# Where the second layernorm gets its input: a VectorE sum in SBUF in place of an accumulation in PSUM

## The chip, the cores and the metric

The kernel runs on all 8 NeuronCores of one Trainium2 chip. The batch of 64 samples is split, 8 to a core, and the cores don't talk to each other. Each core has TensorE (matrix products, which read SBUF and write PSUM), VectorE, ScalarE and GpSimd for the rest, and SyncE, which starts DMA transfers. Each engine runs its own list of instructions in order, and the engines meet only at semaphores. The metric is the device time of the slowest core in microseconds.

## The reference, cut to what matters

```python
x = _layernorm(x + _L0_gnn_ref(x, ...))   # attention over 256 edges      -> x1
x = _layernorm(x + _L1_gnn_ref(x, ...))   # 2 graph layers, then LSTMs    -> x2
x = _layernorm(x + _L2_gnn_ref(x, ...))   # (x + h) / 2 of 2 convolutions -> x3
x = _layernorm(x + _L3_gnn_ref(x, ...))   # masked attention              -> output
```

`_layernorm` takes the mean and the variance over the 128 features of a node and returns (x - m) / sqrt(v + 1e-5). In `_L1_gnn_ref` the values go through four LSTM sweeps over the nodes, with windows of 1, 2, 3 and 4 nodes: 10 steps in all. The change is about the second line: the sum x1 + h, with h the result of the last sweep, and the layernorm of that sum.

## The kernel before, in words

A core's 8 samples form two groups of four (g = 0 and 1). A tile is the 128 nodes by 128 features of one sample, in fp32. A group fills one PSUM bank (four tiles), and half a group (h = 0 and 1: two tiles) is the unit of work after the LSTM. `work_bank(g, h)` and `turn_bank(g, h)` are the four PSUM banks of a group.

**The LSTM.** `UNITS` lists 20 units (k, g), step k of group g, with the groups alternating, so that one group's products run while the other's gates are computed. For each unit TensorE computes four gates (`products`, L623), ScalarE takes their tanh (`gates`, L908), VectorE forms the cell state (`new_cell`, L1154 to L1159), ScalarE takes its tanh (L917), and VectorE writes the hidden state (`new_h`, L1169), which TensorE needs for the next step. The last three units are (9, 0), (8, 1) and (9, 1). The hidden states are stored with features on the partitions, and twice as large as the reference's (both sigmoids are computed through tanh), so a factor of 0.5 stands open.

**The second layernorm's input.** h has features on the partitions, and x1 has nodes there. The kernel before lets TensorE do the turn, the factor and the sum: `residual(g)` (L641) multiplies x1 by an identity into the work banks, and `with_h(g)` (L648) multiplies h by half an identity on top of it. The sum is then in PSUM. For group 0 this stands after unit (8, 1)'s products; for group 1 the residual stands behind the last unit's products, and `with_h(1)` waits for the last hidden state.

**The statistics and the normalised x2.** VectorE reads the sums: `bn_stats` for each tile, `bn_aggr` for the mean and the variance. For group 0 that is `moments_of` (L1116, L1119), placed between units (8, 1) and (9, 1), and GpSimd raises variance + eps to the power -0.5 (L404). For group 1 `x2_stats` and `collect` (L1204, L1210) follow the normalisation of group 0, and ScalarE computes the inverse roots as exp(-0.5 ln(v)) (`half_root`, L884 and L887), one half after the other. `new_x2(g, h)` (L1123) subtracts the mean and multiplies, two tiles a call.

**What follows.** TensorE's list has, after `with_h(1)`: `turn_and_spread` for the two halves of group 0 (L680, L681: a transpose of x2 and its product with the adjacency), bias rows (L685), `conv1` of the two halves (L691, L693), the second convolution, and later `turn_and_spread` of group 1. ScalarE's list has, after its last tanh: a table load, the copy of two weight products (`w3T`, L926), `keep_turned(0, 0)` (L933), `half_root(1, 1, 0)`, `keep_turned(0, 1)`, and so on. `conv1(0, 1)` on TensorE waits for `keep_turned(0, 1)`. `turn_and_spread(0, 1)` waits for the copy of `w3T`, whose source lies in the bank it writes. GpSimd also computes 3 * x2 (`three_x2`, L408), which the third layernorm's input needs.

Of the kernel before, what the change touches and what calls it, by code (L numbers as in the profile page):

```python
# [25 lines left out]
P = 128  # L26
# [19 lines left out]
def build(nc, B, E, HEADS, SKIPS, xt, xn, idx, w_q, early, late, lstm_w, lbias, row_bias, const, out):  # L46
# [16 lines left out]
    with ctx:  # L63
        def sb(name, shape, dt=F32):
            return ctx.enter_context(nc.sbuf_tensor(name, shape, dt))
# [8 lines left out]
        def sb_early(name, shape, dt=F32):  # L74
# [18 lines left out]


        ident = sb("ident", [P, P])
        half_ident = sb("half_ident", [P, P])
        ones = sb("ones", [P, P])
        warm = sb("warm", [P, P], BF16)
        eps_col = sb("eps_col", [P, 1])
# [73 lines left out]
            for n, at in zip(later, places + [None] * len(later))]  # L173
# [17 lines left out]
                 "row_ok sorted_ok ends_ok src_ok logadj_ok log_mm logrow_ok picked_ok one_mm one_ok reset_ok apad_ok q_mm qhi_ok qlo_ok "  # L191
                 "z_mm z_ok l_ok v_mm vhi_ok v_ok logit_mm diff_ok exp_ok ext_mm ext_ok total_mm vd_mm wv_ok y_mm y_ok r1_mm "
                 "x1_ok ax1_mm ax1_ok ax1v_ok h2v_ok maskhi_ok masklo_ok h1_mm h1_ok ah1_mm ah1_ok h2_mm h2_ok rs_mm rs_ok rsrows_ok w3_mm w3_ok "
                 "bias_ok half_ok lws_ok even3_ok even4_ok l_gate l_ig l_f l_cell l_tanh l_h r2_mm x2_ok turned_mm turned_ok "
                 "h1T_mm h1T_ok n2_mm n2_ok conv_mm x3v_ok x3p_ok x3T_mm x3T_ok q3_mm q3_ok v3_mm v3_ok sc_mm max_ok p_ok "
                 "pT_mm pT_ok zz_mm mv_ok root_ok shift_ok out_ok outp_ok outs_ok").split()
        S = {n: sem(n) for n in names}
# [9 lines left out]
        def half_number(g, h):  # L207
            return 2 * g + h + 1
# [16 lines left out]
        def tile(ap, b):  # L225
            return ap[:, b * P:(b + 1) * P]
# [102 lines left out]
        def _(pool):  # L329
# [50 lines left out]
            nc.gpsimd.tensor_scalar(reset[:, 1:E], step[:], RESET, None, ALU.mult).then_inc(S["reset_ok"], 1)  # L380
            pool.wait_ge(S["logrow_ok"], 1)
            nc.gpsimd.tensor_tensor(log_pick[:], log_row[:], dstT.bitcast(F32), ALU.mult).then_inc(S["picked_ok"], 1)
            nc.gpsimd.tensor_scalar(half_ident[:], ident[:], 0.5, None, ALU.mult).then_inc(S["half_ok"], 1)

            pool.wait_ge(S["maskhi_ok"], 1)
            nc.gpsimd.tensor_tensor(mask_lo[:], mask[:], mask_hi[:], ALU.subtract).then_inc(S["masklo_ok"], 1)
# [17 lines left out]
            nc.gpsimd.tensor_tensor(rstd[:, 1, 0, :], var_eps[:], mhalf[:], ALU.pow).then_inc(S["powered_ok"], 1)  # L404

            def three_x2(g, h):
                pool.wait_ge(S["x2_ok"], 2 * half_number(g, h))
                nc.gpsimd.tensor_scalar(one_half(x2_three[:, g, :], h), one_half(x2[:, g, :], h), 3.0, None,  # L408
                                        ALU.mult).then_inc(S["x2w_ok"], 1)

            def other_x3(g):
                pool.wait_ge(S["rstd_ok"], 4 + half_number(g, 1))
# [10 lines left out]
            three_x2(0, 0)  # L423
            three_x2(0, 1)
            three_x2(1, 0)
            three_x2(1, 1)
            other_x3(0)
            other_x3(1)
# [5 lines left out]
        def _(pe):  # L434
# [201 lines left out]
                w = width(k)  # L636
                products(k, g, sweep_mats(STEPS[k][0])[1] - 1, hid[:, g * w:(g + 1) * w], nth(k - 1, g), False, True)

            def residual(g):
                for h in range(2):  # L640
                    mm(work_bank(g, h)[:, 0:HALF], ident[:], one_half(x1[:, g, :], h), start=True, stop=False,  # L641
                       skip_group_check=True)

            def with_h(g):
                pe.wait_ge(S["l_h"], nth(LAST, g))
                for h in range(2):
                    for b in range(2):
                        m = mm(tile(work_bank(g, h), b), h_quads[:, g * GRP + 2 * h + b, :], half_ident[:],  # L648
                               start=False, stop=True, skip_group_check=True)
                    m.then_inc(S["r2_mm"], 1)  # L650

            pe.wait_ge(S["lws_ok"], SKIPS)
            pe.wait_ge(S["half_ok"], 1)
            for k, g in UNITS:
                p, s = STEPS[k][:2]
                before = 0 if p == 1 else nth(k - s - 1, g)
                if p == 1:
                    pe.wait_ge(S[("h2_ok", "h2v_ok")[g]], 1)
                if s:
                    hidden_part(k, g)  # L660
                else:
                    input_part(k, g, before)
                if not is_final(k):
                    input_part(k + 1, g, before)
                if (k, g) == UNITS[-2]:
                    residual(0)
                    with_h(0)
            residual(1)


            pe.wait_ge(S["s_late"], 16)
            mm(turn_bank(0, 1)[:, 0:P], wqT, wkT, start=True, stop=True)
# [2 lines left out]

            def turn_and_spread(g, h):
                for b in range(2):
                    pe.wait_ge(S["x2_ok"], 2 * half_number(g, h) + b - 1)
                    part = tile(one_half(x2[:, g, :], h), b)
                    nc.tensor.transpose(tile(turn_bank(g, h), b), part, ident[:])  # L680
                    m = mm(tile(turn_bank(g, h), 2 + b), part, adjT, start=True, stop=True)  # L681
                m.then_inc(S["turned_mm"], 1)
# [71 lines left out]
                m.then_inc(S["zz_mm"], 1)  # L754


            with_h(1)
            turn_and_spread(0, 0)
            pe.wait_ge(S["w3_ok"], 1)
            turn_and_spread(0, 1)  # L760
# [235 lines left out]
        def _(dve):  # L996
# [111 lines left out]

            def r2_tile(g):

                return lambda b: tile(work_bank(g, b // 2), b % 2)

            def moments_of(j, g, src):

# [30 lines left out]
            def new_cell(k, g):  # L1145
                w, cell = width(k), cell_of(k, g)
                i, gg, f = [gate_out(k, g, q) for q in (SLOT_I, SLOT_G, SLOT_F)] if STEPS[k][1] else \
                    [gate_out(k, g, q) for q in (SLOT_I, SLOT_G)] + [None]
                dve.wait_ge(S["l_ig"], nth(k, g))
                if STEPS[k][1] == 0:  # L1150
                    v.scalar_tensor_tensor(out=cell, in0=i, scalar=1.0, in1=gg,  # L1151
                                           op0=ALU.add, op1=ALU.mult).then_inc(S["l_cell"], 1)
                    return
                v.scalar_tensor_tensor(out=input_gated[:, g, 0:w], in0=i, scalar=1.0, in1=gg,  # L1154
                                       op0=ALU.add, op1=ALU.mult)
                dve.wait_ge(S["l_f"], nth_with_f(k, g))
# [35 lines left out]

            for unit in UNITS:
                new_cell(*unit)
                new_h(*unit)
                if unit == UNITS[-2]:
                    dve.wait_ge(S["r2_mm"], 2)
                    moments_of(1, 0, r2_tile(0))
                    dve.wait_ge(S["mv_ok"], G + 1)
                    v.tensor_scalar(var_eps[:], moments[:, 1, 0, :, 1], LN_EPS, None, ALU.add).then_inc(S["var_ok"], 1)  # L1200
# [15 lines left out]
                return own[0]  # L1216

            def x2_stats(h):
                dve.wait_ge(S["r2_mm"], 2 + half_number(0, h))
                return marked(stats_of(1, 1, h, r2_tile(1)))  # L1220

            def new_x2(g, h):
                if g == 0:
                    dve.wait_ge(S["powered_ok"], 1)
                else:
                    dve.wait_ge(S["rstd_ok"], 2 + half_number(0, h))
                for b in range(2 * h, 2 * h + 2):
                    normalise_tile(1, g, b, r2_tile(g), x2[:, g, :]).then_inc(S["x2_ok"], 1)
# [57 lines left out]
            collect(1, 1, 0, s10)  # L1286
            collect(1, 1, 1, s11)
            new_x2(1, 0)
            new_x2(1, 1)
            keep_n2(0, 0)  # L1290
            keep_n2(0, 1)
            s00 = conv_stats(0, 0)
# [112 lines left out]
```

## Time and profile before

| | |
|---|---|
| median of 3 runs | 114.56 us (114.2 to 115.09) |
| the profiled execution | 114.39 us |
| its span on the slowest core, core 6 | 112.7 us (all cores: 111.6 to 112.7) |
| TensorE products, weight loads | 101.5 us (90% of the span), 84.4 us (75%) |
| VectorE | 69.3 us (61%) |
| ScalarE | 68.2 us (61%) |
| GpSimd | 23.7 us (21%) |

The busy shares are averages over stages with different limits. What matters here is the stretch from 78 to 92 us, where the LSTM ends and the second layernorm and the convolutions begin; the last matrix product starts at about 106 us. Times in the rows below are microseconds from the start of core 6's span. Matrix products are pipelined: the start of one row to the start of the next tells how long the array was taken, and the duration in the row is longer by the way through the array. A product of fp32 tiles is listed as two instructions, a transpose as one.

### The profile page before, as it was taken

What the parts mean: (1) busy time and instruction counts of PE and PEld (TensorE: products, weight loads), DVE (VectorE), ACT (ScalarE), POOL (GpSimd) and SP (SyncE); (2) the same over time, 40 slices, a digit from 0 to 9 for tenths busy, and PEclk for the clock granted to TensorE, in tenths of its full rate; (3) what the DMA queues carried; (4) which work ended last, traced back from release to release, by engine and by line L of the source; (5) the groups of instructions that cost most, each with busy time, mean ns of one, the idle gap of its engine ahead of it and who ended that gap; (6) DMA issues with size and microseconds to landing.
All of it is one profiled execution on the core that took longest, in us unless ns stands there. A gap on an engine that the chain in (4) does not pass through costs nothing.

```text
span 112.7 us, 1894 instructions; the slowest of 8 cores (111.6 to 112.7 us)
## 1 busy us (share of the span) xinstructions
PE 101.5 (90%) x662; PEld 84.4 (75%) x662; DVE 69.3 (61%) x244; ACT 68.2 (61%) x189; POOL 23.7 (21%) x52
## 2 busy tenths in 40 slices
PE   6998998999899999899989998999979999999700
PEld 2377876598599346689979997999968999989600
DVE  0672984999920225446375748566785667978970
ACT  3017988022656889468676876877567263486751
POOL 6747500100000006600000000000065305050460
PEclk9999999999999999999999999999999999999996
DMA  2999991000000000000000000000000000000004
GB/s 66 151 300 309 311 344 45 0 3 0 0 0 6 0 3 3 0 0 0 0 0 6 0 0 0 0 0 6 0 0 0 3 0 0 6 0 3 0 0 186
DMA packets 2314, 4.93 MB, mean 44 GB/s; under 512 B 512, under 2 KB 896, under 8 KB 2304
## 3 DMA queue, kind: packets, MB, share of 16 engines
q1 hardware_dynamic: 2016, 4.74, 14.2%
q8 instruction: 5, 0.08, 0.3%
q10 hardware_dynamic: 288, 0.07, 0.3%
q14 instruction: 5, 0.04, 0.1%
HBM read 4.28 MB, written 0.52 MB: 43 GB/s over the span
## 4 chain that ended last, share of the span: by engine, by line
PE 57%; DVE 20%; ACT 11%; DMA 5%; issue 2%; SPq 1%; ACTq 0%; DVEq 0%
PE ps L623 22%; PE ps L442 5%; DMA we<-early 5%; ACT gate_t L908 4%; DVE wv L1077 2%; PE ps L501 2%; DVE stats L1116 2%; ACT tanh_c L917 2%; PE ps L648 2%; PE ps L613 2%; PE ps L691 2%; PE ps L704 2%; PE ps L732 2%; PE ps L681 2%; PE ps L699 2%
## 5 line engine op out<-in xcount | busy, mean ns | idle before, releaser
L908 ACT ACTIVATE gate_t<-ps,gate_bias 128x128 f32<-128x128 f32 (+3 forms) x72 | 25.3, 421 | 4.6 <-PE ps L623 4.0
L623 PE MATMUL ps<-hid,lw 128*128 128x128 f32 (+2 forms) x96 | 15.2, 307 | 0.5 <-DVE hid L1169 0.4
L623 PEld LDWEIGHTS ps<-hid,lw 128*128 128x128 f32 x96 | 13.4, 191 | 1.5 <-DVE hid L1169 1.1
L623 PE MATMUL ps<-h_all,lw 128*128 128x256 f32 (+1 forms) x40 | 11.9, 450 | 0.0
L623 PEld LDWEIGHTS ps<-h_all,lw 128*128 128x128 f32 x40 | 7.5, 188 | 4.5 <-issue 3.3
L917 ACT ACTIVATE tanh_c<-gate_t 128x128 f32<-128x128 f32 (+2 forms) x18 | 6.2, 344 | 7.2 <-DVE gate_t L1159 6.3
L623 PE MATMUL ps<-h_quads,lw 128*128 128x128 f32 x60 | 7.9, 278 | 0.5 <-DVE h_quads L1169 0.5
L404 POOL TENSOR_TENSOR rstd<-var_eps,mhalf 128x4 f32<-128x4 f32 x1 | 1.0, 1040 | 34.1 <-DVE var_eps L1200 34.1
L884 ACT ACTIVATE log_var<-moments,ln_eps 128x2 f32<-128x2 f32 (+1 forms) x12 | 3.5, 293 | 7.6 <-DVE moments L1210 5.0
L623 PEld LDWEIGHTS ps<-h_quads,lw 128*128 128x128 f32 x60 | 7.2, 192 | 0.9 <-DVE h_quads L1169 0.9
L623 PE MATMUL ps<-h_thirds,lw 128*128 128x168 f32 x44 | 7.2, 311 | 0.4 <-DVE h_thirds L1169 0.4
L1154 DVE SCALAR_TENSOR_TENSOR input_gated<-gate_t 128x128 f32<-128x128 f32 (+2 forms) x12 | 3.9, 327 | 5.6 <-ACT gate_t L908 5.6
L623 PEld LDWEIGHTS ps<-h_thirds,lw 128*128 128x128 f32 x44 | 6.7, 188 | 0.7 <-issue 0.6
L454 PE MATMUL ps<-warm 128*128 128x512 bf16 x18 | 6.0, 500 | 1.1 <-DVE warm L1006 1.1
L1169 DVE SCALAR_TENSOR_TENSOR hid<-gate_t,tanh_c 128x128 f32<-128x128 f32 (+2 forms) x12 | 3.9, 328 | 4.9 <-ACT tanh_c L917 4.9
L393 POOL COPY h_thirds<-h_all 128x168 f32<-128x168 f32 x2 | 1.2, 614 | 23.6 <-DVE h_all L1169 23.6
L1151 DVE SCALAR_TENSOR_TENSOR gate_t<-gate_t 128x512 f32<-128x512 f32 (+3 forms) x8 | 3.7, 456 | 3.4 <-ACT gate_t L908 3.3
L454 PEld LDWEIGHTS ps<-warm 128*128 128x128 bf16 x18 | 2.1, 123 | 4.1 <-issue 2.4
L1123 DVE TENSOR_SCALAR x<-ps,moments,rstd 128x128 f32<-128x128 f32 x12 | 4.2, 402 | 1.6 <-ACT rstd L887 1.6
L414 POOL TENSOR_SCALAR x<-u_s,moments,rstd 128x128 f32<-128x128 f32 x4 | 3.1, 792 | 8.5 <-ACT rstd L887 8.5
L1143 DVE TENSOR_SCALAR h_all<-ps 128x512 f32<-128x512 f32 x1 | 0.7, 692 | 6.1 <-PE ps L613 6.1
L877 ACT ACTIVATE y_s<-ps 128x512 f32<-128x512 f32 x2 | 1.2, 598 | 5.3 <-PE ps L586 5.3
(212 smaller groups left out, 240.8 us busy)
## 6 DMA issues: line engine op xcount, KB each, us to landing
lw<-lstm_w SPq DMA_DIRECT2D x3, 512.0 KB, 11.0
wl<-late SPq DMA_DIRECT2D x1, 704.0 KB, 10.2
xT<-xt SPq DMA_DIRECT2D x2, 256.0 KB, 5.2
x<-xn SPq DMA_DIRECT2D x1, 512.0 KB, 7.5
out<-o_s SPq DMA_DIRECT2D x2, 256.0 KB, 2.3
we<-early SPq DMA_DIRECT2D x1, 256.0 KB, 6.1
lw<-lstm_w SPq DMA_DIRECT2D x1, 256.0 KB, 7.8
rb<-row_bias SPq DMA_DIRECT2D x1, 192.0 KB, 6.0
```

The source lines that it names most:

```text
L414: nc.gpsimd.tensor_scalar(tile(x3[:, g, :], b), tile(u_s[:, g, :], b), moments[:, 2, g, b, 0:1], rstd[:, 2, g, b:b + 1], ALU.subtract, ALU ...
L442: m = mm(tile(dst, b), tile(src_s, b), w, start=start, stop=True, skip_group_check=not start)
L454: mm(at, warm[:], per_group_row(warm[:]), start=True, stop=True)
L501: m = mm(bank(g, 2 + half)[:, b * E:(b + 1) * E], part[:, g * GRP + 2 * half + b, :], endsT, start=part is q_hi and b == 0, stop=part is q ...
L623: m = mm(gate_at(k, g, q), lw[:, mat, q, :], h, start=opens and opens_bank(k, q), stop=True, skip_group_check=True)
L884: activation(log_var[:, j, g, of], moments[:, j, g, of, 1], ACT.Ln, bias=ln_eps[:, 0:1] if j == 2 else ln_eps[:, 1:2]).then_inc(S["root_ok ...
L908: m = activation(gate_out(k, g, q), gate_at(k, g, q), ACT.Tanh, scale=0.5 if p == 1 else 0.25, bias=gate_bias[:, p - 1, q:q + 1])
L917: activation(tanh_of(k, g), cell_of(k, g), ACT.Tanh, scale=0.5).then_inc(S["l_tanh"], 1)
L1123: return v.tensor_scalar(tile(dst, b), src(b), moments[:, j, g, b, 0:1], rstd[:, j, g, b:b + 1], ALU.subtract, ALU.mult)
L1151: v.scalar_tensor_tensor(out=cell, in0=i, scalar=1.0, in1=gg, op0=ALU.add, op1=ALU.mult).then_inc(S["l_cell"], 1)
L1154: v.scalar_tensor_tensor(out=input_gated[:, g, 0:w], in0=i, scalar=1.0, in1=gg, op0=ALU.add, op1=ALU.mult)
L1169: return v.scalar_tensor_tensor(out=out, in0=one, scalar=1.0, in1=other, op0=ALU.add, op1=ALU.mult)
```

## The change

Four things change. `residual` is gone, and so are `half_ident` and the semaphore for it. `with_h` becomes `turn_h`: four plain transposes of h a group, into the same places in PSUM. VectorE adds: `add_h(g, h)` computes 0.5 * (turned h) + x1 for two tiles in one instruction into a new SBUF buffer `r2`, and waits until it has been written; the statistics and the normalisation read `r2`. And the normalisation of the last half, `new_x2(1, 1)`, moves from VectorE to GpSimd as `last_x2`, between `three_x2(1, 0)` and `three_x2(1, 1)`.

```diff
-            def residual(g):
-                for h in range(2):
-                    mm(work_bank(g, h)[:, 0:HALF], ident[:], one_half(x1[:, g, :], h), start=True, stop=False,
-                       skip_group_check=True)
-
-            def with_h(g):
+            def turn_h(g):
                 pe.wait_ge(S["l_h"], nth(LAST, g))
                 for h in range(2):
                     for b in range(2):
-                        m = mm(tile(work_bank(g, h), b), h_quads[:, g * GRP + 2 * h + b, :], half_ident[:],
-                               start=False, stop=True, skip_group_check=True)
+                        m = nc.tensor.transpose(tile(work_bank(g, h), b), h_quads[:, g * GRP + 2 * h + b, :], ident[:])
                     m.then_inc(S["r2_mm"], 1)
...
                 if (k, g) == UNITS[-2]:
-                    residual(0)
-                    with_h(0)
-            residual(1)
-
+                    turn_h(0)
...
             def r2_tile(g):
-                return lambda b: tile(work_bank(g, b // 2), b % 2)
+                return lambda b: tile(r2[:, g, :], b)
+
+            def add_h(g, h):
+
+                dve.wait_ge(S["r2_mm"], half_number(g, h))
+                m = v.scalar_tensor_tensor(out=one_half(r2[:, g, :], h), in0=work_bank(g, h)[:, 0:HALF], scalar=0.5,
+                                           in1=one_half(x1[:, g, :], h), op0=ALU.mult, op1=ALU.add)
+                done(m)
...
             for unit in UNITS:
                 new_cell(*unit)
+                if unit == UNITS[-2]:
+                    add_h(0, 0)
                 new_h(*unit)
                 if unit == UNITS[-2]:
-                    dve.wait_ge(S["r2_mm"], 2)
+                    add_h(0, 1)
                     moments_of(1, 0, r2_tile(0))
...
             def x2_stats(h):
-                dve.wait_ge(S["r2_mm"], 2 + half_number(0, h))
+                add_h(1, h)
                 return marked(stats_of(1, 1, h, r2_tile(1)))
...
             new_x2(1, 0)
-            new_x2(1, 1)
             keep_n2(0, 0)
...
+            def last_x2():
+                pool.wait_ge(S["rstd_ok"], 4)
+                for b in range(2, GRP):
+                    nc.gpsimd.tensor_scalar(tile(x2[:, 1, :], b), tile(r2[:, 1, :], b), moments[:, 1, 1, b, 0:1],
+                                            rstd[:, 1, 1, b:b + 1], ALU.subtract, ALU.mult).then_inc(S["x2p_ok"], 1)
...
             three_x2(1, 0)
+            last_x2()
             three_x2(1, 1)
```

VectorE's list at the end of unit (8, 1) and up to the last cell state. `ps` is PSUM; `own_dve` is VectorE's wait for its own result. Before:

```order
L1159 SCALAR_TENSOR_TENSOR gate_t<-cell_kept,input_gated 128x128 [waits own_dve]
L1169 SCALAR_TENSOR_TENSOR hid<-gate_t,tanh_c 128x128 [waits l_tanh]
L1116 BN_STATS stats<-ps 128x6 [waits r2_mm]
L1116 BN_STATS stats<-ps 128x6 x3
L1119 BN_AGGR moments<-stats 128x2 [waits own_dve]
```

And in the change:

```order
L1168 SCALAR_TENSOR_TENSOR gate_t<-cell_kept,input_gated 128x128 [waits own_dve]
L1118 SCALAR_TENSOR_TENSOR r2<-ps,x1 128x256 [waits r2_mm]
L1178 SCALAR_TENSOR_TENSOR hid<-gate_t,tanh_c 128x128 [waits l_tanh,own_dve]
L1118 SCALAR_TENSOR_TENSOR r2<-ps,x1 128x256 [waits r2_mm]
L1125 BN_STATS stats<-r2 128x6 [waits own_dve]
L1125 BN_STATS stats<-r2 128x6 x3
L1128 BN_AGGR moments<-stats 128x2 [waits own_dve]
```

One sum now stands ahead of the hidden state of unit (8, 1), and one behind it.

VectorE's list after the last hidden state, from the last tile of `new_x2(0, 1)` to `keep_n2`. Before:

```order
L1123 TENSOR_SCALAR x2_49<-ps,moments,rstd 128x128
L1204 BN_STATS stats<-ps 128x6 [waits r2_mm]
L1204 BN_STATS stats<-ps 128x6
L1204 BN_STATS stats<-ps 128x6 [waits r2_mm]
L1204 BN_STATS stats<-ps 128x6
L1210 BN_AGGR moments<-stats 128x2 [waits own_dve]
L1210 BN_AGGR moments<-stats 128x2
L1210 BN_AGGR moments<-stats 128x2 [waits own_dve]
L1210 BN_AGGR moments<-stats 128x2
L1123 TENSOR_SCALAR x2_49<-ps,moments,rstd 128x128 [waits rstd_ok]
```

And in the change:

```order
L1132 TENSOR_SCALAR x2_49<-r2,moments,rstd 128x128
L1118 SCALAR_TENSOR_TENSOR r2<-ps,x1 128x256 [waits r2_mm]
L1215 BN_STATS stats<-r2 128x6 [waits own_dve]
L1215 BN_STATS stats<-r2 128x6
L1118 SCALAR_TENSOR_TENSOR r2<-ps,x1 128x256 [waits r2_mm]
L1215 BN_STATS stats<-r2 128x6 [waits own_dve]
L1215 BN_STATS stats<-r2 128x6
L1221 BN_AGGR moments<-stats 128x2 [waits own_dve]
L1221 BN_AGGR moments<-stats 128x2
L1221 BN_AGGR moments<-stats 128x2 [waits own_dve]
L1221 BN_AGGR moments<-stats 128x2
```

Both sums of group 1 stand ahead of the first aggregate of group 1.

TensorE's list from the last input part on, before:

```order
L623 MATMUL ps<-h_quads,lw 128x128 x3
L641 MATMUL ps<-x1,ident 128x256 x2
L648 MATMUL ps<-half_ident,h_quads 128x128 [waits l_h]
L648 MATMUL ps<-half_ident,h_quads 128x128 x3
L623 MATMUL ps<-hid,lw 128x128 [waits l_h]
L623 MATMUL ps<-hid,lw 128x128 x3
L641 MATMUL ps<-x1,ident 128x256 x2
L672 MATMUL ps<-wl 128x128 [waits s_late]
L673 MATMUL ps<-wl 128x128
L648 MATMUL ps<-half_ident,h_quads 128x128 [waits l_h]
```

And in the change:

```order
L632 MATMUL ps<-h_quads,lw 128x128 x3
L652 MATMUL ps<-ident,h_quads 128x128 [waits l_h]
L652 MATMUL ps<-ident,h_quads 128x128 x3
L632 MATMUL ps<-hid,lw 128x128 [waits l_h]
L632 MATMUL ps<-hid,lw 128x128 x3
L671 MATMUL ps<-wl 128x128 [waits s_late]
L672 MATMUL ps<-wl 128x128
L652 MATMUL ps<-ident,h_quads 128x128 [waits l_h]
```

The two pairs of residual products are gone, and the rest keeps its order.

## Rows read from the trace of the kernel before

**Rows 1.** The chain that ended last, share of the span by engine
```profile
PE 57%; DVE 20%; ACT 11%; DMA 5%; issue 2%; SPq 1%; ACTq 0%; DVEq 0%
```

**Rows 2.** TensorE's timeline: start, us, engine, line, operation, count, [idle before, releaser]
```profile
78.00 1.03 PE L641 MATMUL ps<-x,ident 128*128 128x256 f32 x4
...
79.76 1.06 PE L623 MATMUL ps<-hid,lw 128*128 128x128 f32 x8
80.66 1.03 PE L641 MATMUL ps<-x,ident 128*128 128x256 f32 x4
...
82.94 1.16 PE L648 MATMUL ps<-half_ident,h_quads 128*128 128x128 f32 x8 [0.81 <-DVE h_quads L1169]
83.94 0.27 PE L680 MATMUL ps<-ident,x 128*128 128x128 f32 x1
...
84.60 0.27 PE L680 MATMUL ps<-ident,x 128*128 128x128 f32 x1
...
86.41 0.63 PE L691 MATMUL ps<-turned,wl 128*128 128x256 f32 x2
...
90.19 0.27 PE L680 MATMUL ps<-ident,x 128*128 128x128 f32 x1
```

**Rows 3.** VectorE's timeline, the same columns
```profile
78.65 0.29 DVE L1159 SCALAR_TENSOR_TENSOR gate_t<-cell_kept,input_gated 128x128 f32<-128x128 f32 x1
79.32 0.29 DVE L1169 SCALAR_TENSOR_TENSOR hid<-gate_t,tanh_c 128x128 f32<-128x128 f32 x1 [0.38 <-ACT tanh_c L917]
79.96 0.89 DVE L1116 BATCH_NORM_STATS2 stats<-ps 128x6 f32<-128x128 f32 x4 [0.35 <-PE ps L648]
...
82.59 0.29 DVE L1169 SCALAR_TENSOR_TENSOR h_quads<-gate_t,tanh_c 128x128 f32<-128x128 f32 x1 [0.38 <-ACT tanh_c L917]
82.80 1.36 DVE L1123 TENSOR_SCALAR x<-ps,moments,rstd 128x128 f32<-128x128 f32 x4
84.08 0.88 DVE L1204 BATCH_NORM_STATS2 stats<-ps 128x6 f32<-128x128 f32 x4
84.88 0.37 DVE L1210 BATCH_NORM_AGGREGATE moments<-stats 128x2 f32<-128x6 f32 x4
...
89.73 0.42 DVE L1238 SCALAR_TENSOR_TENSOR u_s<-ps,x_three 128x256 f32<-128x256 f32 x1 [0.46 <-PE ps L709]
90.19 0.49 DVE L1204 BATCH_NORM_STATS2 stats<-u_s 128x6 f32<-128x128 f32 x2
...
97.84 0.59 DVE L1123 TENSOR_SCALAR x<-u_s,moments,rstd 128x128 f32<-128x128 f32 x2
98.34 0.24 DVE L1210 BATCH_NORM_AGGREGATE moments<-stats 128x2 f32<-128x6 f32 x2
```

**Rows 4.** ScalarE's timeline, the same columns
```profile
83.87 0.37 ACT L926 COPY w3T<-ps 128x256 f32<-128x256 f32 x1
84.80 0.58 ACT L933 COPY turned<-ps 128x512 f32<-128x512 f32 x1 [0.56 <-PE ps L681]
85.28 0.30 ACT L884 ACTIVATE log_var<-moments,ln_eps 128x2 f32<-128x2 f32 x1
...
85.72 0.57 ACT L933 COPY turned<-ps 128x512 f32<-128x512 f32 x1
```

**Rows 5.** GpSimd's timeline, the same columns
```profile
86.66 0.85 POOL L408 TENSOR_SCALAR x_three<-x 128x256 f32<-128x256 f32 x1 [1.37 <-DVE x L1123]
...
93.64 1.58 POOL L414 TENSOR_SCALAR x<-u_s,moments,rstd 128x128 f32<-128x128 f32 x2 [4.44 <-ACT rstd L887]
```

**Rows 6.** Busy us by stretch, core 6: TensorE, weight loads, VectorE, ScalarE, GpSimd, clock, DMA
```profile
82.00:84.00 2.00, 1.19 (x11) 1.06 (x10) 1.62 (x6) 1.72 (x3) 0.98 (x2) 1.00 0.00 0
```

**Rows 7.** The same view, core 2, behind its last product
```profile
107.00:108.00 1.00, 0.00 (x0) 0.00 (x0) 0.54 (x7) 0.55 (x3) 1.00 (x2) 0.74 0.00 0
```

**Rows 8.** TensorE's timeline again, the products that only warm it
```profile
1.12 4.58 PE L454 MATMUL ps<-warm 128*128 128x512 bf16 x12 [1.12 <-DVE warm L1006]
...
27.31 1.46 PE L454 MATMUL ps<-warm 128*128 128x512 bf16 x6
```

More of the change, by code:

```diff
@@ L95, in build @@
         ident = sb("ident", [P, P])
-        half_ident = sb("half_ident", [P, P])
+        r2 = sb("r2", [P, G, BANK])
         ones = sb("ones", [P, P])
@@ L193, in build @@
                  "x1_ok ax1_mm ax1_ok ax1v_ok h2v_ok maskhi_ok masklo_ok h1_mm h1_ok ah1_mm ah1_ok h2_mm h2_ok rs_mm rs_ok rsrows_ok w3_mm w3_ok "
-                 "bias_ok half_ok lws_ok even3_ok even4_ok l_gate l_ig l_f l_cell l_tanh l_h r2_mm x2_ok turned_mm turned_ok "
+                 "bias_ok lws_ok even3_ok even4_ok l_gate l_ig l_f l_cell l_tanh l_h r2_mm x2_ok x2p_ok turned_mm turned_ok "
                  "h1T_mm h1T_ok n2_mm n2_ok conv_mm x3v_ok x3p_ok x3T_mm x3T_ok q3_mm q3_ok v3_mm v3_ok sc_mm max_ok p_ok "
@@ L382, in _ @@
             nc.gpsimd.tensor_tensor(log_pick[:], log_row[:], dstT.bitcast(F32), ALU.mult).then_inc(S["picked_ok"], 1)
-            nc.gpsimd.tensor_scalar(half_ident[:], ident[:], 0.5, None, ALU.mult).then_inc(S["half_ok"], 1)
             pool.wait_ge(S["maskhi_ok"], 1)
@@ L406, in three_x2 @@
             def three_x2(g, h):
-                pool.wait_ge(S["x2_ok"], 2 * half_number(g, h))
+                if (g, h) == (1, 1):
+                    pool.wait_ge(S["x2p_ok"], 2)
+                else:
+                    pool.wait_ge(S["x2_ok"], 2 * half_number(g, h))
                 nc.gpsimd.tensor_scalar(one_half(x2_three[:, g, :], h), one_half(x2[:, g, :], h), 3.0, None,
                                         ALU.mult).then_inc(S["x2w_ok"], 1)
+            def last_x2():
[3 more added lines that the diff above has]
+                                            rstd[:, 1, 1, b:b + 1], ALU.subtract, ALU.mult).then_inc(S["x2p_ok"], 1)
             def other_x3(g):
@@ L647, in with_h @@
                     for b in range(2):
-                        m = mm(tile(work_bank(g, h), b), h_quads[:, g * GRP + 2 * h + b, :], half_ident[:],
-                               start=False, stop=True, skip_group_check=True)
+                        m = nc.tensor.transpose(tile(work_bank(g, h), b), h_quads[:, g * GRP + 2 * h + b, :], ident[:])
                     m.then_inc(S["r2_mm"], 1)
             pe.wait_ge(S["lws_ok"], SKIPS)
-            pe.wait_ge(S["half_ok"], 1)
             for k, g in UNITS:
@@ L677, in turn_and_spread @@
                 for b in range(2):
-                    pe.wait_ge(S["x2_ok"], 2 * half_number(g, h) + b - 1)
+                    if (g, h) == (1, 1):
+                        pe.wait_ge(S["x2p_ok"], b + 1)
+                    else:
+                        pe.wait_ge(S["x2_ok"], 2 * half_number(g, h) + b - 1)
                     part = tile(one_half(x2[:, g, :], h), b)
@@ L754, in attend @@
                 m.then_inc(S["zz_mm"], 1)
-            with_h(1)
+            turn_h(1)
             turn_and_spread(0, 0)
```

## The prediction

> **What bounds the kernel now.** I read the chain of waits first: 57% of it is TensorE and 20% VectorE [rows 1]. A microsecond taken from TensorE is therefore worth something only where TensorE isn't itself waiting. TensorE's timeline tells where that is. It waits once in this stretch: 0.81 us, until 82.94, for the last hidden state [rows 2]. From 82.94 to past 104 its rows follow one another without an idle entry, so whatever delays it in there is paid in full at the end, and whatever is saved ahead of 82.94 is lost in that wait.
>
> VectorE sets the moment 82.94. It takes the statistics of group 0 at 79.96, runs through to the last cell state, and writes the last hidden state at 82.59 [rows 3]. Then it normalises group 0 (four tiles from 82.80), takes group 1's statistics from 84.08 and starts the aggregates at 84.88.
>
> ScalarE is the third thing to see. Its list is in order: the weight copy at 83.87, the turned tiles of half (0, 0) at 84.80, the logarithm of group 1's first variances at 85.28, the turned tiles of half (0, 1) at 85.72 to 86.29 [rows 4]. TensorE's conv1(0, 1), at 86.41, needs that last copy: only 0.12 us lie between. The logarithm stands ahead of the copy, so a late variance delays a convolution that has nothing to do with it.
>
> **Part by part.**
>
> *Residual products, gone.* The first pair and the four half-identity products behind it fill 78.00 to 79.76; the second pair starts at 80.66 [rows 2]. The second pair lies ahead of the 0.81 us wait and is worth nothing. The first pair and half of the products behind it end earlier, but unit (9, 1)'s hidden part, at 79.76, needs the hidden state of unit (8, 1), written at 79.32 to 79.61 [rows 2, 3]. At most 0.1 us comes free there. What lies on the path behind it is VectorE, so I count nothing.
>
> *Transposes in place of products.* A product is two passes, a transpose one, and a pass of 128 columns takes 0.11 us (eight from 79.76 to 80.66) [rows 2]. turn_h(1) saves four: the eight took 1.00 us (82.94 to 83.94), and it will be 0.56. This saving lies on the path, at first.
>
> *The sum on VectorE.* The nearest row has the same form, PSUM and SBUF in, 256 columns, SBUF out: 0.42 us, and the statistics that need it start 0.46 after it [rows 3]. I take 0.46 for each of the four. Group 0's first sum starts when the cell state of unit (8, 1) leaves (78.65 + 0.29, less some overlap) and ends at about 79.36, where the tanh allows the hidden state at 79.32: 0.04 lost. The second sum comes behind it (about 79.58, as the next instruction starts 0.21 after such a row in the case of 82.59 and 82.80) and lets the statistics start at about 80.05 in place of 79.96. So the last cell state, the last hidden state and the weight copy behind them come **0.1 us later**: hidden state 82.69, TensorE's turn_h(1) 83.04, weight copy done at 84.34.
>
> *TensorE up to conv1(0, 1).* turn_h(1) from 83.04 to 83.60; turn_and_spread(0, 0) takes 0.66 (83.94 to 84.60) and ends at 84.26; the next one needs the weight copy and starts at 84.39. From there to conv1(0, 1) it was 1.81 us (84.60 to 86.41) [rows 2]. TensorE would be ready for conv1(0, 1) at 86.20, 0.21 earlier than before.
>
> *VectorE up to the variance.* Normalising starts at 82.90. From PSUM four tiles took 1.28 us (82.80 to 84.08); from SBUF two take 0.50 (97.84 to 98.34), so four take 1.00, to 83.90 [rows 3]. Then, for each half, the sum, 0.46, and two statistics, 0.40 (four took 84.08 to 84.88): 1.72, to 85.62. Two aggregates take 0.25: the first half's variances are there at 85.87, and ScalarE's logarithm starts at **85.91** where it started at 85.28. The turned copy ends 1.01 after that start (85.28 to 86.29) [rows 4], at 86.92, and conv1(0, 1) starts at 86.97. That is 0.56 later than before, with TensorE idle for 0.77 us. Behind an idle stretch TensorE restarts slowly: eight passes took 1.00 from 82.94, but 0.90 from 79.76 [rows 2]. That is another 0.10.
>
> **Sum: 0.56 + 0.10 = +0.66 us.** Nothing behind conv1(0, 1) takes it back, as TensorE has no wait there before. Bounds: if the sum costs 0.42 and its wait nothing, +0.4; if all four sums pay their full length with no overlap, +0.9.
>
> On reading x2's source from SBUF: the row says 0.25 a tile against 0.32 from PSUM. The Trainium skill (VectorE: DVE Perf Modes, The TRN2 errata) tabulates 58 cycles plus half the columns for such an SBUF source in fp32, and 120 plus all columns for PSUM, at 0.96 GHz: an estimate of 0.13 us less a tile in place of 0.07. By the page the sum would be +0.42; by the rows it is +0.66.
>
> *GpSimd normalises the last half.* The inverse roots of (1, 0) are there 0.53 after the logarithm starts, at 86.44; VectorE's two tiles are done at about 87.0, and three_x2(1, 0), 0.85, ends at 87.9. Two tiles take 1.58 there [rows 5], so they are ready at 88.7 and 89.5. TensorE asks for the first at 90.19 + 0.66 = 90.85 and for the second 0.33 later [rows 2]. The cover is 2.1 and 1.7 us: cost nothing. Should GpSimd be slower by more, the tile is late by what is missing. The 0.73 us that VectorE no longer spends there bring nothing, as its next work (n2 of half (0, 0)) is then waiting for TensorE. half_ident's making on GpSimd had no one waiting for it.
>
> **The rivals.**
>
> *A: ScalarE isn't held, not slower.* If VectorE had room for the sums, the variance would be in time, and the saved passes would show: TensorE at conv1(0, 1) by 86.20, -0.21 us, **114.35 us**. It decides this way if the logarithm starts by 86.20 - 0.05 - 1.01 = 85.14, and it is break-even at 85.35. I get 85.91, and the two sums that stand ahead of it cost 0.92; they would have to be almost free. For it: the normalisation from SBUF might be quicker than its row. Against: the sum's price comes from an instruction of the same form. 0.13.
>
> *B: TensorE's clock falls.* Before, TensorE idled 0.81 us here and the granted clock stayed at 1.00, 2.4 GHz [rows 6]. In the change it does less: idle from turn_h(0)'s end (78.45) to 79.70, from the weight products (about 81.05) to 83.04, and 0.77 before conv1(0, 1), over 4 of the 8.5 us. On core 2 the clock fell to 0.50, 1.2 GHz, between 107 and 108 [rows 7], with its matrix products over. At the lower level a pass takes twice as long. A stay there has a price in the rows: the first twelve warming products took 4.58 us, while six later took 1.46, so twelve would be 2.92: 1.7 us [rows 8]. Less the idle 0.77 that it partly fills, it adds 0.9 to 1.7 to the sum: **116.0 to 116.9 us**. Any one of eight cores is enough, as the slowest counts. Against: no stretch before the kernel's end shows a fall. 0.27. The Trainium skill (TensorE: Matmul & The Clock Gate, Part 4: PE-mode transpose) says that transposes don't count as busy for the clock; by that rule the eight that now replace products would make this rival likelier, and the rows can't tell, as the clock was 1.00 around the four transposes from 83.94 to 85.
>
> *C: GpSimd is late.* If its instructions took twice as long beside VectorE, three_x2(1, 0) and last_x2 would end at 87.05 + 1.70 + 3.16 = 91.91, against the 91.18 at which TensorE asks: 0.73 more, **115.9 us**. It decides from about 1.64 us a tile, against 0.79 in the row. 0.04.
>
> That the transposes don't come out as one pass would change little: turn_h(1) would end at 84.04, turn_and_spread at 84.70, conv1(0, 1) would be possible at 86.8, still ahead of 86.97.
>
> **How the numbers follow.** The sum stands against the profiled execution: 114.39 + 0.66 = 115.05. That execution was 0.17 below the median of the three runs, so against the median it is 114.56 + 0.66 = **115.2 us**, with its own range 114.9 to 115.6. Its chance is 0.50; with A 0.13, B 0.27 and C 0.04, 0.06 is left for what I don't see. The range 114.4 to 116.6 holds the forecast, C, the better half of A and most of B. One per cent (1.15 us) is about what can be told from no change. Slower by more than that (over 115.7): nearly all of B, C, and a little of the rest, 0.33. Faster by more: 0.04, as no named case reaches it. Within: 0.63.
>
> **What would show it.** In the profile after: VectorE's sums at 0.42 us each; the logarithm of group 1's first half starting near 85.9 and preceded by an idle wait of about 1 us for the moments; TensorE's conv1(0, 1) with an idle stretch of 0.8 us before it, put down to ScalarE's turned copy; turn_h(1) about 0.56 long; GpSimd's two tiles with no one waiting; everything behind shifted as a block. The forecast is wrong if the clock shows 0.5 between 80 and 90 on some core (B), if no idle entry stands before conv1(0, 1) (A), or if TensorE waits for GpSimd's tiles (C).

## The result, and the profile after

The changed kernel takes 115.3 us (median of 17 runs) against 114.55 for the kernel before, measured on the same chip. The ratio is 1.0063 with a 95% interval of 1.0047 to 1.0079: 0.7 us slower, clear of noise, and under the one per cent that was called the limit of "no change". The forecast was 115.2, with a range of 114.4 to 116.6. (Some executions are disturbed, with the cores of one die up to 10% longer; they occur with the kernel before too, and the ratios leave them out, the medians of whole sets don't.)

The profiled execution took 115.14 us; its slowest core is core 0, with a span of 113.4. TensorE is busy for 99.1 us in place of 101.5, so the products that the change removes are gone. The chain has moved from TensorE to VectorE and ScalarE, against 57%, 20% and 11% in [rows 1]:

```profile
PE 50%; DVE 24%; ACT 14%; DMA 6%; issue 2%; SPq 1%; ACTq 0%; DVEq 0%
```

VectorE's timeline of the changed kernel, to be read beside [rows 3]:

```profile
78.75 0.29 DVE L1168 SCALAR_TENSOR_TENSOR gate_t<-cell_kept,input_gated 128x128 f32<-128x128 f32 x1
78.96 0.42 DVE L1118 SCALAR_TENSOR_TENSOR r<-ps,x 128x256 f32<-128x256 f32 x1
79.49 0.29 DVE L1178 SCALAR_TENSOR_TENSOR hid<-gate_t,tanh_c 128x128 f32<-128x128 f32 x1
79.70 0.42 DVE L1118 SCALAR_TENSOR_TENSOR r<-ps,x 128x256 f32<-128x256 f32 x1
80.15 0.87 DVE L1125 BATCH_NORM_STATS2 stats<-r 128x6 f32<-128x128 f32 x4
...
82.76 0.29 DVE L1178 SCALAR_TENSOR_TENSOR h_quads<-gate_t,tanh_c 128x128 f32<-128x128 f32 x1 [0.38 <-ACT tanh_c L919]
82.97 1.19 DVE L1132 TENSOR_SCALAR x<-r,moments,rstd 128x128 f32<-128x128 f32 x4
84.08 0.41 DVE L1118 SCALAR_TENSOR_TENSOR r<-ps,x 128x256 f32<-128x256 f32 x1
84.53 0.49 DVE L1215 BATCH_NORM_STATS2 stats<-r 128x6 f32<-128x128 f32 x2
84.93 0.41 DVE L1118 SCALAR_TENSOR_TENSOR r<-ps,x 128x256 f32<-128x256 f32 x1
85.37 0.49 DVE L1215 BATCH_NORM_STATS2 stats<-r 128x6 f32<-128x128 f32 x2
85.78 0.36 DVE L1221 BATCH_NORM_AGGREGATE moments<-stats 128x2 f32<-128x6 f32 x4
```

ScalarE's timeline, beside [rows 4]:

```profile
84.04 0.37 ACT L928 COPY w3T<-ps 128x256 f32<-128x256 f32 x1
84.47 0.58 ACT L935 COPY turned<-ps 128x512 f32<-128x512 f32 x1
86.04 0.29 ACT L886 ACTIVATE log_var<-moments,ln_eps 128x2 f32<-128x2 f32 x1 [0.99 <-DVE moments L1221]
86.36 0.20 ACT L889 ACTIVATE rstd<-log_var 128x2 f32<-128x2 f32 x1
86.47 0.57 ACT L935 COPY turned<-ps 128x512 f32<-128x512 f32 x1
```

And TensorE's, beside [rows 2]:

```profile
79.84 1.16 PE L632 MATMUL ps<-hid,lw 128*128 128x128 f32 x8 [1.13 <-DVE hid L1178]
...
83.11 0.66 PE L652 MATMUL ps<-ident,h_quads 128*128 128x128 f32 x4 [1.67 <-DVE h_quads L1178]
83.60 0.27 PE L682 MATMUL ps<-ident,x 128*128 128x128 f32 x1
...
84.47 0.33 PE L682 MATMUL ps<-ident,x 128*128 128x128 f32 x1
...
87.09 0.70 PE L693 MATMUL ps<-turned,wl 128*128 128x256 f32 x2 [0.64 <-ACT turned L935]
...
90.94 0.27 PE L682 MATMUL ps<-ident,x 128*128 128x128 f32 x1
```

The two profiles are of different cores, whose LSTMs end at slightly different moments, so distances are compared and not times. From the cell state of unit (8, 1) to ScalarE's logarithm it was 6.63 us (78.65 to 85.28) and is 7.29 (78.75 to 86.04): +0.66. ScalarE stands idle 0.99 us for it, with the tiles of half (0, 1) already in PSUM. TensorE's conv1(0, 1), which had no wait before, waits 0.64 us for the copy, and 0.64 or 0.65 us on each of the other seven cores. From the same cell state to the first tile of half (1, 1) on TensorE (90.19 and 90.94) it was 11.54 us and is 12.19: **+0.65**. Of this, 0.58 is there at the start of conv1(0, 1) (7.76 us before, 8.34 now), and 0.07 comes between its start and half (1, 1). No wait stands between that tile and 104 us in either profile.

GpSimd's part, beside [rows 5]:

```profile
87.29 0.85 POOL L410 TENSOR_SCALAR x_three<-x 128x256 f32<-128x256 f32 x1 [1.93 <-DVE x L1132]
88.13 1.58 POOL L416 TENSOR_SCALAR x<-r,moments,rstd 128x128 f32<-128x128 f32 x2
```

It is done at 89.71, and TensorE asks from 90.94 on: no one waits for it.

### The profile page after: what moved, and what is told of

It reads as the page before. It is cut to its first block, busy times and chain, and to the rows that moved or that the text cites. A ratio compares the mean times of both kernels' runs of the same rounds, so it can differ in the third digit from the quotient of the medians.

```text
span 113.4 us, 1866 instructions; the slowest of 8 cores (112.6 to 113.4 us)
## 1 busy us (share of the span) xinstructions
PE 99.1 (87%) x646; PEld 81.9 (72%) x646; DVE 69.8 (62%) x246; ACT 68.2 (60%) x189; POOL 24.8 (22%) x53
## 4 chain that ended last, share of the span: by engine, by line
PE 50%; DVE 24%; ACT 14%; DMA 6%; issue 2%; SPq 1%; ACTq 0%; DVEq 0%
PE ps L632 20%; DMA we<-early 6%; PE ps L451 5%; ACT gate_t L910 5%; ACT tanh_c L919 2%; DVE wv L1079 2%; PE ps L510 2%; DVE stats L1125 2%; DVE gate_t L1168 2%; DVE cell_kept L1166 2%; PE ps L622 2%; PE ps L706 2%; PE ps L701 2%; PE ps L734 2%; DVE stats L1215 2%
## 5 line engine op out<-in xcount | busy, mean ns | idle before, releaser
L463 PE MATMUL ps<-warm 128*128 128x512 bf16 x18 | 5.5, 468 | 1.1 <-DVE warm L1008 1.1
L428 POOL TENSOR_SCALAR o_s<-r,moments,rstd 128x128 f32<-128x128 f32 x4 | 3.1, 792 | 5.1 <-ACT rstd L889 5.0
```

The costliest lines, as they stand in the source:

```text
L428: nc.gpsimd.tensor_scalar(tile(o_s[:, 0, :], b), tile(r4[:, 0, :], b), moments[:, 3, 0, b, 0:1], rstd[:, 3, 0, b:b + 1], ALU.subtract, ALU ...
L463: mm(at, warm[:], per_group_row(warm[:]), start=True, stop=True)
```

## The experiments

Theory: two sums on VectorE stand ahead of the aggregates of group 1's first half; ScalarE waits for these with a copy behind it that TensorE needs. Rivals: the sums' length as such, GpSimd's part, and TensorE's clock. Each ratio is to the kernel before, run on the same chip beside it (median 114.31 or 114.32). Experiments 1 to 4 ran on one chip, 5 to 8 on a second and 9 to 11 on a third.

**1. Only ScalarE's order.** `e1_turned_first`:

```diff
-            half_root(1, 1, 0)
             keep_turned(0, 1)
+            half_root(1, 1, 0)
```

> The changed kernel with one swap in ScalarE's list: keep_turned(0, 1) stands ahead of half_root(1, 1, 0). My theory (TensorE's conv1(0, 1) is held by the turned copy, and that by the logarithm ahead of it): the 0.64 us idle before conv1(0, 1) and most of the slow restart go, conv1(0, 1) starts 0.79 us earlier (86.30 in place of 87.09 on core 0), the time is 115.3 - 0.85 = 114.45, ratio to the kernel before 0.999. Rival 1 (the loss is spread over VectorE's longer list and GpSimd's late tiles): the copy comes earlier but the time stays at 115.2 to 115.3, as the next waits take the place. Rival 2 (the loss lies elsewhere, such as in the longer idle stretches of TensorE ahead of 83): no change.

Measured: 114.86 us, ratio 1.0036 (1.0006 to 1.0065). The scatter says more than the median: of the 11 runs behind the ratio, 5 lie between 113.98 and 114.26, and 6 between 114.79 and 115.67. The profile of a run of the second kind (115.15 us) shows seven cores with spans of 111.4 to 112.4, and core 7 with 113.3. Busy time by stretch of core 7 (the columns are those of [rows 6]; the clock is the third number from the end):

```profile
80.00:82.00 2.00, 0.59 (x6) 0.40 (x4) 1.52 (x10) 1.29 (x6) 1.04 (x1) 1.00 0.00 0
82.00:84.00 2.00, 1.70 (x13) 1.51 (x14) 1.97 (x8) 1.94 (x3) 1.19 (x2) 0.96 0.01 4
84.00:86.00 2.00, 2.00 (x9) 1.87 (x9) 1.26 (x8) 1.15 (x4) 0.51 (x1) 0.50 0.00 0
86.00:88.00 2.00, 2.00 (x8) 1.61 (x7) 0.60 (x2) 0.85 (x4) 0.85 (x1) 0.68 0.00 0
```

and of core 6 in the same execution:

```profile
84.00:86.00 2.00, 2.00 (x15) 1.84 (x14) 1.50 (x10) 1.56 (x5) 0.64 (x1) 1.00 0.00 0
```

Core 7's clock is at 0.50, 1.2 GHz, and it gets 9 instructions done in 2 us where core 6 does 15. TensorE's timeline on core 7 shows the cost: conv1(0, 0) has two pairs, and each takes 0.85 us in place of 0.43. From turn_h(1) to the products behind conv1(0, 1) it is 5.70 us (82.26 to 87.96) on core 7 and 4.05 (82.38 to 86.43) on core 6, so the fall costs 1.65 us where no wait stands behind it.

```profile
82.26 0.66 PE L652 MATMUL ps<-ident,h_quads 128*128 128x128 f32 x4 [1.67 <-DVE h_quads L1178]
...
85.21 1.05 PE L693 MATMUL ps<-turned,wl 128*128 128x256 f32 x2
86.06 1.06 PE L695 MATMUL ps<-turned,wl 128*128 128x256 f32 x2
86.91 0.78 PE L693 MATMUL ps<-turned,wl 128*128 128x256 f32 x2
```

So rival B of the prediction exists, and it is why the ratio missed the 0.999 that was expected. Beside it the swap does what the theory said: conv1(0, 1) follows conv1(0, 0) without a wait, and the runs without a fall are 0.2 us faster than the kernel before. A fall of this length leaves a mark in each run's list of cores: a mean clock of 0.974 to 0.976. In the 13 profiled executions two cores have such a mean, core 7 here and core 6 of `e3_vector_normalises`; both have the fall, at about the same place, and the 102 others, all at 0.978 or more, have a clock of 1.00 from 78 to 104 us. I count the cores with 0.976 or less.

| kernel | cores with such a fall | median of runs with none, with one or more |
|---|---|---|
| the kernel before (three sets of 23 runs) | 0 of 552 | 114.32, none |
| the change | 8 of 128 | 115.13, 115.47 |
| e1_turned_first | 7 of 88 | 114.12, 115.23 |
| e2_early_aggregate | 7 of 88 | 114.23, 115.32 |
| e3_vector_normalises | 5 of 40 | 114.99, 115.20 |
| the eight other kernels below | 0 of 544 | see there |

On the chip of experiments 1 to 4, the three kernels with the change's list on TensorE have 19 falls on 216 cores, and the kernel before and `e4_before_with_sums`, both with the old list, have none on 232. So the falls come with the change and not with group 1's sums on VectorE. That TensorE's list is what does it, with waits of 1.1 and 1.67 us where the old one waits 0.8 us once, is the plain reading, and 5 to 7 and 11 bear on it.

**2. Only VectorE's order.** `e2_early_aggregate`:

```diff
             s10 = x2_stats(0)
-            s11 = x2_stats(1)
             collect(1, 1, 0, s10)
+            s11 = x2_stats(1)
```

> The changed kernel with the first half's aggregates taken ahead of the second half's sum: collect(1, 1, 0) stands between x2_stats(0) and x2_stats(1) on VectorE. ScalarE's order is as in the change. My theory (what makes the logarithm late is the second sum and its statistics ahead of the first aggregate): the logarithm starts about 0.7 us earlier (85.33 in place of 86.04), conv1(0, 1) at about 86.4, the time is 115.3 - 0.75 = 114.55, ratio 1.000. Rival (the sums' own length on VectorE is what costs, wherever they stand): the total work of VectorE is the same here, so 115.3.

Measured: 114.89, ratio 1.0041 (1.0012 to 1.0069), again in two heaps, 114.23 without a fall. Here too the expected ratio (1.000) is met only by the runs without a fall. ScalarE's logarithm stands 0.28 us idle for the moments in place of 0.99:

```profile
85.10 0.30 ACT L886 ACTIVATE log_var<-moments,ln_eps 128x2 f32<-128x2 f32 x1 [0.28 <-DVE moments L1221]
```

The sums' length on VectorE is unchanged here, and in the runs without a fall the loss is gone. So what costs is the work that stands ahead of the first aggregate, the second sum and its statistics, and not VectorE's work as a whole.

**3. VectorE normalises the last half again.** `e3_vector_normalises` calls `new_x2(1, 1)` behind `new_x2(1, 0)` as before, and GpSimd has no `last_x2`.

> The changed kernel with new_x2(1, 1) back on VectorE, GpSimd without last_x2. My theory: VectorE waits there for TensorE (1.5 us before n2), and TensorE asks for the tiles 2 us after they are ready, so the move costs and brings nothing: 115.3, ratio 1.006. Rival (GpSimd's tiles or its later three_x2 hold someone): faster, 115.0 or less. Rival (the move hides part of the loss): slower, up to 0.6 us.

Measured: 115.1, ratio 1.0070 (1.0053 to 1.0087), no different from the change. GpSimd's part neither costs nor brings.

**4. The sums alone, on the kernel before.** `e4_before_with_sums`:

```diff
                 dve.wait_ge(S["r2_mm"], 2 + half_number(0, h))
+                done(v.scalar_tensor_tensor(out=one_half(unused_sum[:], h), in0=work_bank(1, h)[:, 0:HALF],
+                                            scalar=0.5, in1=one_half(x1[:, 1, :], h), op0=ALU.mult, op1=ALU.add))
```

> The kernel before with two sums more on VectorE, one ahead of each half of group 1's statistics, of the same form and length as the change's, written to a buffer that no one reads. All of TensorE's products stay. My theory: the logarithm starts 0.92 us later (86.2), conv1(0, 1) starts at 87.3 with an idle stretch of about 0.8 before it: 114.55 + 0.95 = 115.5, ratio 1.008, more than the change's loss by what its transposes and its reads from SBUF save. Rival (the sums are cheap, and the loss of the change comes from what was done to TensorE's list or to GpSimd): no change, 114.6.

Measured: 115.0, ratio 1.0072 (1.0055 to 1.0089), and no fall on 48 cores. The two sums by themselves make a loss as large as the change's, with TensorE's list untouched. VectorE has the sums, ScalarE's row has the wait, and TensorE's has it in turn:

```profile
83.56 0.41 DVE L1221 SCALAR_TENSOR_TENSOR unused_sum<-ps,x 128x256 f32<-128x256 f32 x1
...
85.27 0.37 DVE L1211 BATCH_NORM_AGGREGATE moments<-stats 128x2 f32<-128x6 f32 x4
```

```profile
85.53 0.30 ACT L885 ACTIVATE log_var<-moments,ln_eps 128x2 f32<-128x2 f32 x1 [0.67 <-DVE moments L1211]
```

```profile
86.59 0.70 PE L692 MATMUL ps<-turned,wl 128*128 128x256 f32 x2 [0.55 <-ACT turned L934]
```

It is 0.7 us, not the 0.95 expected: the first sum starts at 83.56 and the aggregates at 85.27, so with the sums the stretch is 1.71 us where it was 0.80. That is the 0.9 expected. But ScalarE had 0.10 to 0.15 us in hand before (moments in at about 85.13, logarithm at 85.28 behind the copy), which the expectation had left out.

**5 and 6. Work for TensorE in its waits.** Both kernels get this; `f1_turned_first_filled` on top of `e1_turned_first`, `f2_after_filled` on top of the change:

```diff
                     turn_h(0)
+                    keep_warm(4, bank(0, 0))
...
             mm(turn_bank(0, 1)[:, P:2 * P], wvT, wo, start=True, stop=True).then_inc(S["w3_mm"], 1)
+            keep_warm(7, bank(1, 2))
```

> e1_turned_first with work for TensorE in its two idle stretches: four warming products (bf16, 512 columns) behind turn_h(0) and seven behind the weight products, into banks that are overwritten later. In e1_turned_first TensorE's granted clock was 0.50 on one core (core 7) from 84 to 87, and that core's span was 113.3 against about 112.0 on the others. Theory 1 (the idle stretches that the change opens let the clock fall on single cores now and then, and the slowest core then costs over 1 us): with the stretches filled no core falls, and every run is at what the undisturbed runs of e1_turned_first had, 114.1, ratio 0.998 to the kernel before. Theory 2 (the falls are chance of that chip, as in any kernel): they go on, median 114.8 as in e1_turned_first, ratio 1.004.

> The changed kernel with the same eleven warming products and ScalarE's list as in the change. Theory 1 (the change's loss is two things: the held turned copy, 0.7 us on every core in every run, and a fall of the clock on single cores): the first stays, the second goes; 114.35 + 0.7 = 115.05, ratio 1.006, with less scatter than the change has. Theory 2 (all of the loss is the clock): ratio 0.999. Theory 3 (all of it is the held copy): as the change, 1.006, with the same scatter.

Measured: f1 114.13, ratio 0.9985 (0.9975 to 0.9996), no fall on 88 cores, and its runs lie between 114.0 and 114.6. f2 114.94, ratio 1.0069 (1.0042 to 1.0096), no fall on 56 cores. Both as theory 1 has it: there are no falls, and what is left of the change's loss is the held copy, 114.94 - 114.31 = 0.63 us. The two kernels differ only in ScalarE's order and ran on the same chip without a fall, so that order is worth 0.8 us (114.94 against 114.13). That it is the filling that ended the falls is likely, but not shown by itself: no kernel with the emptied waits ran on this second chip, where the falls might be absent for another reason. The falls cost the change little (115.47 against 115.13), since a core whose clock has fallen works through part of the time in which it would have waited. In f1's profile TensorE's wait for the last hidden state is down from 1.67 us to this:

```profile
80.85 1.67 PE L463 MATMUL ps<-warm 128*128 128x512 bf16 x7
82.68 0.66 PE L652 MATMUL ps<-ident,h_quads 128*128 128x128 f32 x4 [0.16 <-DVE h_quads L1180]
```

**7. One removed pair put back.** `f3_turned_first_residual` is `e1_turned_first` and this behind the loop over `UNITS`, its result overwritten:

```diff
+            for h in range(2):
+                mm(work_bank(1, h)[:, 0:HALF], ident[:], one_half(x1[:, 1, :], h), start=True, stop=True,
+                   skip_group_check=True)
```

> e1_turned_first with the second pair of residual products put back where it stood (x1 of group 1 times the identity, into the work banks, overwritten by the transposes behind it): 0.87 us of TensorE in the 1.7 us that it waits for the last hidden state. Theory 1 (what the change removed from that wait had kept the clock up): fewer or no falls, median 114.1 to 114.3, ratio 0.998 to 1.000. Theory 2 (only full filling helps, or the transposes are what lets it fall): falls as often as in e1_turned_first, 1.004.

Measured: 114.03, ratio 0.9972 (0.9962 to 0.9982), no fall on 88 cores. This fits theory 1, that the residual products, which looked worthless for being hidden in a wait, had kept the clock up, with the same gap as in 5 and 6: it ran on the second chip. TensorE waits 0.8 us for the last hidden state here, as in the kernel before.

**8. All mends.** `f4_all` is the change with the orders of 1 and 2, the warming products of 5, and ScalarE's weight copy moved:

```diff
             for unit in UNITS:
                 gates(*unit)
+                if unit == UNITS[-1]:
+                    act.wait_ge(S["w3_mm"], 1)
+                    copy(w3T[:].rearrange("p k n -> p (k n)"), turn_bank(0, 1)[:, 0:2 * P]).then_inc(S["w3_ok"], 1)
                 squash(*unit)
```

> The changed kernel with all mends: keep_turned(0, 1) ahead of half_root(1, 1, 0), the first aggregates ahead of the second sum, the warming products, and ScalarE's copy of the weight products moved ahead of its last tanh and the table load (in the change TensorE waits for it from 84.15 to 84.47, as the load takes 1.28 us until 84.03). My theory: conv1(0, 1) starts another 0.35 us earlier than in f1_turned_first, 113.75, ratio 0.994 to 0.995. Rival: VectorE or ScalarE is next in line at once, and it stays at 114.1, ratio 0.998.

Measured: **113.72 us, ratio 0.9947 (0.9933 to 0.9961)**, faster than both kernels. The copy of the weights now runs at 81.38, in a wait of ScalarE's, and TensorE has no wait from the last hidden state on: turn_h(1) starts at 82.89 and conv1(0, 1) at 85.85, 2.96 us later, against 3.98 in the change (83.11 to 87.09) and 3.47 before (82.94 to 86.41):

```profile
82.89 0.66 PE L652 MATMUL ps<-ident,h_quads 128*128 128x128 f32 x4 [0.16 <-DVE h_quads L1180]
...
85.85 0.59 PE L695 MATMUL ps<-turned,wl 128*128 128x256 f32 x2
```

**9. The same with two passes.** `g1_all_two_passes` is `f4_all` with `mm(..., ident[:], start=True, stop=True)` in `turn_h`.

> f4_all with h turned by ordinary products with the identity, two passes a tile as before, instead of transposes. What it tells: what the four passes saved in turn_h(1) are worth once nothing else is in the way. My theory: TensorE runs without a wait from the last hidden state to conv1(0, 1), so turn_h(1) is 0.44 us longer and all of it is paid: 113.72 + 0.44 = 114.16, ratio 0.9985. Rival (the gain of f4_all comes from the mends to the lists, not from the transposes): stays at 113.7, 0.995.

Measured: 114.35, ratio 1.0007 (0.9990 to 1.0024), 0.6 us more than `f4_all` (expected 0.44; the two ran on different chips, with the kernel before at 114.31 and 114.32). So the saving of the transposes is real and is what the mends bring to light. Turning takes 0.99 us there (82.84 to 83.83) and 0.49 in `f4_all`, which is 0.50 of the 0.6; the other 0.1 I can't place.

**10. The orders alone, on the kernel before.** `g2_before_mended` has the two orders and the moved weight copy.

> The kernel before, with its residual products and its sum in PSUM, and the three changes of order alone: keep_turned(0, 1) ahead of half_root(1, 1, 0), the first aggregates ahead of the second half's statistics, the weight copy ahead of ScalarE's last tanh. My theory: TensorE has no wait between 82.94 and 104 before, so none of them has anything to gain: ratio 1.000. Rival (the orders are better in themselves): 0.997 or less.

Measured: 114.39, ratio 1.0004 (0.9992 to 1.0016). The orders are worth nothing without the change.

**11. The change with two passes.** `e5_two_passes`.

> The changed kernel with h turned by ordinary two-pass products, all else as in the change. My theory: TensorE's 0.64 us idle ahead of conv1(0, 1) takes up the 0.44 us, so the time is that of the change, ratio 1.006 to 1.007; the saving of the transposes is hidden in the change. Rival (the transposes are what lets the clock fall): fewer falls of single cores than in the change and a little faster, 1.005.

Measured: 115.09, ratio 1.0062 (1.0046 to 1.0078): the transposes' saving is wholly hidden in the change. TensorE's wait for the turned copy is 0.4 us in place of 0.6, and the rest of the longer turn is taken up by the 0.2 us that `turn_and_spread(0, 1)` no longer waits for the weight copy. No fall on 32 cores, against 8 of 128 in the change; with so few this could be chance, or the third chip. The wait ahead of unit (9, 1)'s products is also shorter here, 0.7 us in place of 1.1. So whether the transposes have a part in the falls stays open: 5 to 8 have them and no fall, but on the second chip and with the waits filled. What would settle it is the change and `f3_turned_first_residual` run in turn on one chip.

## Why the prediction was right, point by point

- **What bounds.** Right: the wait for the last hidden state swallowed what was taken from TensorE ahead of it, and a delay of conv1(0, 1) was paid in full (+0.65 us at half (1, 1)). In the time, the runs without a fall are at +0.58 (115.13 against 114.55), and the falls lift the median to +0.75. So the median came out at the forecast with a part in it that the sum doesn't have.
- **The sum on VectorE.** Predicted 0.46 each; 0.45 (84.08 to 84.53) and 0.44 (84.93 to 85.37). Predicted shift of the chain up to the last hidden state 0.1; the statistics start 1.40 us behind the cell state (78.75 to 80.15) in place of 1.31: 0.09.
- **Normalising from SBUF.** Predicted 1.00 us for four tiles, from the row of two; 1.11 (82.97 to 84.08), so it saves 0.17 and not 0.28. This term was too favourable by 0.11. The estimate from the page (the Trainium skill, VectorE: DVE Perf Modes, The TRN2 errata) was further off: 0.13 less a tile would have given 0.76, where 0.28 a tile was measured against 0.32 from PSUM, 0.04 less. By it the sum would have been +0.42.
- **The logarithm.** Predicted +0.63; +0.66.
- **TensorE up to conv1(0, 1).** turn_h(1) predicted 0.56, took 0.49: four transposes behind a wait paid 0.05 of slow start, where about 0.11 had been left in. The start behind the weight copy, predicted 0.13 of waiting, came at 84.47, 0.2 behind the products ahead of it. Wait for the turned copy, predicted 0.77, seen 0.64; the row counts it from the products' modelled end. conv1(0, 1) predicted 0.56 later, came 0.58 later; the slow restart behind it predicted 0.10, seen 0.07. One figure on the side was wrong: with two passes a tile conv1(0, 1) would by the prediction's own terms be possible at 86.5 (84.70 + 1.81) and not at 86.8; what it was for, that the copy still comes later, holds in e5.
- **GpSimd.** No cost, as predicted; the cover is 2.0 us for the first tile (88.92 to 90.94), predicted 2.1. e3 confirms it.
- **A.** Didn't happen in the change, but its price was right: with ScalarE's order mended, and no fall, 114.12 to 114.13, 0.2 less than before, where -0.21 was worked out.
- **B.** I gave it as an alternative to the forecast, with 0.27. It is an addition that comes and goes: 6 of 16 runs have a core with a fall, though the profiled one has none. By the prediction's own sign (a clock of 0.5 on some core between 80 and 90) the forecast's mechanism is incomplete in those runs. B's price was mis-sized: the prediction had +0.9 to +1.7 on top of the sum, and in the change such runs are +0.34 in the median. The 1.7 us of a fall was near (1.65 in e1), by luck: the granted clock in the stretch of [rows 8] that it was taken from, 1 to 6 us, is 1.00, so those rows don't show the lower level. What was too small is the overlap. In `e3_vector_normalises`, with the same waits as the change, core 6 with its fall needs 5.69 us from turn_h(1) to the products behind conv1(0, 1) (82.51 to 88.20) against 4.95 in the change's profile (83.11 to 88.06), so 0.74 of the 1.65 is left; and the time counts the slowest of eight cores, which is above the middle one without a fall too. Where no wait is left behind it (e1) it is +1.1 in the time. The cause of the falls goes no further than this: they come with the change (19 of 216 cores against 0 of 232 on one chip), and the emptied waits on TensorE are the likely part of it. The rule cited in the prediction, that transposes don't count as busy for the clock (the Trainium skill, TensorE: Matmul & The Clock Gate, Part 4: PE-mode transpose), is neither borne out nor excluded: with the waits filled, the clock stayed at 1.00 around the transposes.
- **How near the sum was.** From the start of the normalisation to the logarithm 3.01 us were predicted (82.90 to 85.91) and 3.07 seen (82.97 to 86.04): the 0.11 of the normalisation is partly made up by the two sums, 0.03, and by a shorter way from the aggregates to the logarithm, 0.26 (85.78 to 86.04) where 0.29 was counted. So the agreement of +0.66 and +0.65 owes something to small errors that cancel.

## What to carry to other kernels

Work added to one engine is priced by what stands behind it in the list of the engine that waits for it: here 0.9 us on a VectorE that was 61% busy cost 0.65, because a copy that had nothing to do with it stood behind the wait, and swapping two lines gave it back. Products removed from an engine's wait save nothing there and may cost the clock, as the falls here suggest: look at the granted clock of every core in several executions, not at the mean time alone, before calling hidden work worthless. And a change that is slower may hold a gain that another wait hides: undoing the waits turned +0.6% into -0.5%.

## What the runs showed of the hardware that I had not expected

- The clock falls on single cores in a part of the executions, where TensorE waits 1.1 and 1.67 us with 1.6 us of products between. The same program on the seven other cores of e1's profiled execution keeps 1.00. While it lasts, from about 83.9 to 87.3 in the profile above, a product takes twice as long.
- With one pair of residual products, 0.87 us, in the longer of the two waits, none of 88 cores had a fall (on a chip on which the emptied list did not run).
- In these rows the slow start behind a wait doesn't grow with the wait: four transposes took 0.49 us behind 0.16 us of idling (f4) and behind 1.67 (the change), and eight passes of products 0.99 behind 0.15 (g1) and 1.00 behind 0.81 (before), against 0.90 in a running stream.
